# A fused transformer layer in fp32 on one NeuronCore: a larger ring for the attention values, and three more slots whose product with the values is made one slot later

## The chip, the cores and the metric

The kernel runs on one NeuronCore of a Trainium2 chip. TensorE (PE in the profile; its weight loads are PEld) multiplies matrices, VectorE (DVE), ScalarE (ACT) and GpSimd (POOL) do the elementwise work, SyncE (SP) starts DMAs. The metric is the device time of one execution in microseconds, lower is better. A difference of less than about 0.5% (5.2 us here) can't be told from no change.

## The reference

One layer over 2048 tokens of width 512: attention with 16 heads of 32, then a mixture of experts with a shared expert, both with a residual and a layer norm behind. The change lies in the attention:

```python
qkv = (x @ w_qkv).reshape(B, S, 3, H, D)
q, k, v = qkv[:, :, 0], qkv[:, :, 1], qkv[:, :, 2]
q, k = unit_norm(q), unit_norm(k)                 # per head
q, k = rope(q), rope(k)                           # every second head
logits = einsum('bshd,bthd->bhst', q, k) * q_gain
attn = softmax(where(causal, logits, min))
y = einsum('bhst,bthd->bshd', attn, v) @ w_out
```

## The kernel before

The heads are taken in 4 groups of 4. A group has 4 chunks of 512 queries; chunk i needs the key tiles (128 keys each) 0 to 4i+3, so a group is 40 **slots**, one per pair of a query chunk and a key tile (4, 8, 12 and 16 of them, so chunk 3 has the slots 24 to 39). `ORDER` is the order of the key tiles within a chunk.

For each slot, PE computes the transposed scores of the 4 heads (`pe_scores`, L1516, in two halves of two heads), ACT takes the exponential in two halves (`act_exp`, L1663, into a ring of 4 buffers, or into `key_sum` for the first slot of a chunk that is summed on DVE), and PE multiplies the exponentials with the values (`pe_values`, L1566). The values of slot n are normally multiplied behind the scores of slot n+1. The column sums of the softmax come from PE for some slots (L1563, a product with ones), for the others DVE adds the exponentials into `key_sum` (L1788). GpSimd sets the masked part of diagonal tiles to zero (L1545); the chunk's later operations wait for that.

The queries, keys and values of the next group are made within the same slots: `pe_project` (L1480, twelve matmuls per token tile, into one bank of PSUM that all of them share), three copies on ACT out of that bank (`act_copy_qkv`: queries and keys L1624, their squares L1627, values L1631), on DVE and GpSimd the norms and the rotation (L1739 to L1772), on PE the turning into the layout for the scores (`pe_turn`, L1494), then DMAs. Tables fix the slot of each: `PROJECT_AT` puts the four tiles of the next group's first chunk in the slots 25, 26, 27 and 28 and those of the second in 31, 33, 36 and 37; the norms of the first chunk stand in slot 28, its rotation in slot 29, the turning of its queries in slot 32. Groups 0, 1 and 2 have a next group.

Each engine runs its own program in order and waits on semaphores. Three waits matter here. The projection of a tile waits until ACT has copied the tile before it (`qkv_copied`). In VectorE's program the additions start behind the product of the chunk's first summed slot (slot 25 in chunk 3), and the norms and the rotation stand behind the additions of the slots 26, 27 and 28:

```python
def dve_add_keys(g, slot):
    wait_exponents(nc.vector, g, slot)
    nc.vector.wait_ge(pv_done, SLOTS * g + first_added(g, i) + 1)
```

and the turning waits for the rotation:

```python
def pe_turn(g, c, which):
    if which == 0:
        nc.tensor.wait_ge(q_roped, 2 * (C + 1))
```

A slot in `HELD` that carries a projection skips the product of the slot before it; the next slot then makes two, behind its own scores, projection and turning. In the kernel before these are the slots 1, 3, 5, 9, 11, 33 and 37. The values of all 16 key tiles of a group lie in `v_sb`; a tile is overwritten for the next group once the last product with it is done, for which ACT waits on `pv_done` before the copy of L1631.

Of the kernel before, what the change touches and what calls it, by code (L numbers as in the profile page):

```python
# [27 lines left out]
F32 = mybir.dt.float32  # L28
# [8 lines left out]
P = 128  # L37
T, D = 2048, 512
NT, KC = T // P, D // P
HEADS, HD = 16, 32  # L40
HG = 4
NG = HEADS // HG
CH = 512
NC, TPC = T // CH, CH // P
# [10 lines left out]
SLOTS = STEP_AT[-1]  # L55
# [44 lines left out]
def direct_of(g):  # L100

    return DIRECT_LAST if isinstance(g, int) and g == NG - 1 else DIRECT
# [6 lines left out]
def work_at(table, slot, g):  # L109

    at, at_first = table
    if g == 0:
        for (c, part), n in at_first.items():
            if n == slot:
                yield 0, c, part
    else:
        for (c, part), n in at.items():
            if n == slot:
                yield g, c, part
    if g + 1 < NG:  # L120
        for (c, part), n in at.items():
            if n == slot - SLOTS:
                yield g + 1, c, part
# [3 lines left out]
TURN, STACK = (TURN_AT, TURN_FIRST), (STACK_AT, STACK_FIRST)  # L127


HELD = {1, 3, 5, 9, 11, 33, 37}  # L130


def held(g, slot):

    return slot in HELD and any(True for _ in work_at(PROJECT, slot, g))


def step_of(slot):

    i = max(n for n in range(NC) if STEP_AT[n] <= slot)  # L140
    return i, ORDER[i][slot - STEP_AT[i]]


def slot_of_key(i, j):

    return STEP_AT[i] + ORDER[i].index(j)
# [7 lines left out]
def build(nc, x, x_across, w_qkv, w_out, q_gain, gate_w, w_gate, w_up, w_down, sw_gate, sw_up, sw_down,  # L154
          rope_cos, rope_sin, numbers, out):
    with ExitStack() as ctx:
        def sem(name):
            return ctx.enter_context(nc.semaphore(name))
# [5 lines left out]
        def at(name, offset, shape, dt):  # L164
            size = int(np.prod(shape[1:])) * (2 if dt == BF16 else 4)
            assert BASE + offset + size <= TOP, (name, offset, size)
            return nc.alloc_sbuf_tensor_at(name, shape, dt, offset=BASE + offset)
# [5 lines left out]
        k_stack = at("k_stack", 65536, [P, HG, T], F32R)  # L173
        q_stack = at("q_stack", 98304, [P, 2, HG, CH], F32R)
        v_sb = at("v_sb", 114688, [P, NT, P], F32)
        wqkv_h = at("wqkv_h", 122880, [P, KC, 3 * P], F32R)
        wqkv_l = at("wqkv_l", 129024, [P, KC, 3 * P], F32R)
        probs = at("probs", 135168, [P, 4, HG, CH], F32)
# [45 lines left out]
        qkv_done, qkv_copied = sem("qkv_done"), sem("qkv_copied")  # L224
# [6 lines left out]
        scores_ready, exp_done, pv_done = sem("scores_ready"), sem("exp_done"), sem("pv_done")  # L231
# [1101 lines left out]
        def later(g):  # L1333

            return not isinstance(g, int) or g > 0
# [17 lines left out]
        def is_first(g, slot):  # L1353

            return slot not in direct_of(g) and slot == first_added(g, step_of(slot)[0])

        def exponents(g, slot):

            return key_sum[:] if is_first(g, slot) else probs[:, slot % 4]

        def qkv_bank(n):

            return scores[:, 1, n % 3, :] if n < EARLY and n % 3 < 2 else qkv_ps
# [168 lines left out]
        def wait_exponents(engine, g, slot):  # L1532

            if is_selected(slot):
                engine.wait_ge(masked, selects(g, slot))
            else:
                engine.wait_ge(exp_done, 2 * (SLOTS * g + slot) + 2)

        def pool_mask(g, slot):
# [5 lines left out]
            nc.gpsimd.affine_select(out=block, in_=block, compare_op=ALU.is_ge, fill=0.0, base=0,  # L1545
                                    pattern=[[0, HG], [1, P]], channel_multiplier=-1).then_inc(masked, 1)

        def pe_values(g, slot):
            i, j = step_of(slot)
            n, step = SLOTS * g + slot, NC * g + i  # L1550
            if i in ADDING and slot == STEP_AT[i + 1] - 1:
                pe_sums(g, i)
            wait_exponents(nc.tensor, g, slot)
            if slot == STEP_AT[i] and (later(g) or i):
                nc.tensor.wait_ge(y_copied, step)
            lo = max(0, (j - TPC * i) * P)
            last = STEP_AT[i + 1] - 1
            if slot in direct_of(g):
                first = min(direct_of(g) & set(range(STEP_AT[i], STEP_AT[i + 1]))) == slot
                if first and (later(g) or i):  # L1560
                    nc.tensor.wait_ge(sums_read, step)
                for h in range(HG):
                    nc.tensor.matmul(sums_ps[HD * h:HD * (h + 1), lo:CH], ones[:], exponents(g, slot)[:, h, lo:CH],  # L1563
                                     start=first, stop=(slot == last))
            for h in range(HG):
                mm = nc.tensor.matmul(y_ps[HD * h:HD * (h + 1), lo:CH],  # L1566
                                      v_sb[:, j, HD * h:HD * (h + 1)], exponents(g, slot)[:, h, lo:CH],
                                      start=(slot == STEP_AT[i]), stop=(slot == last))
            mm.then_inc(pv_done, 1)

        def pe_sums(g, i):

            nc.tensor.wait_ge(sum_dve, added(g, STEP_AT[i + 1] - 1))
            for h in range(HG):
                mm = nc.tensor.matmul(sums_ps[HD * h:HD * (h + 1), :], ones[:], key_sum[:, h, :],
                                      start=False, stop=(STEP_AT[i + 1] - 1 not in direct_of(g)))
            mm.then_inc(sums_done, 1)

        @block.tensor
        def _(pe):  # L1580
            pe.wait_ge(consts_ready, 1)
            for kind, n in OPENING:
                if kind == "p":
                    pe_project(0, n // TPC, n % TPC)
                else:
                    pe_turn(0, n // 2, n % 2)
            def group(g):
                for slot in range(SLOTS):
                    pe_scores(g, slot)
                    for work in work_at(PROJECT, slot, g):  # L1590
                        pe_project(*work)
                    for work in work_at(TURN, slot, g):
                        pe_turn(*work)
                    if held(g, slot):
                        continue
                    if slot and held(g, slot - 1):
                        pe_values(g, slot - 2)
                    if slot or later(g):
                        pe_values(g if slot else g - 1, (slot - 1) % SLOTS)

            each_group(pe, group)
            pe_values(NG - 1, SLOTS - 1)
            tail_tensor(pe)


        def squares_of(g, c):

            return (squares, squares_second, squares_third, squares)[c] if not later(g) else squares
# [5 lines left out]
        def act_copy_qkv(g, c, tt):  # L1614
            C = NC * g + c
            n = 4 * C + tt
            nc.scalar.wait_ge(qkv_done, n + 1)
            if tt == 0 and (later(g) or c >= 2):
                nc.scalar.wait_ge(turned, 2 * (C - 1))
            if tt == 0 and c == 0:  # L1620
                nc.scalar.wait_ge(w_high, g + 1)
                nc.scalar.wait_ge(w_low, g + 1)
            rows = qkv_bank(n)[:, 0:2 * P].rearrange("p (w h d) -> p w h d", w=2, h=HG)
            nc.scalar.copy(qk[c % 2][:, :, tt], rows)  # L1624
            if tt == 0 and (later(g) or c == 3):
                nc.scalar.wait_ge(norm_steps, 13 * (C - 1) + 1)
            nc.scalar.activation(squares_of(g, c)[:, :, tt], rows, ACT.Square)  # L1627
            if later(g):

                nc.scalar.wait_ge(pv_done, SLOTS * (g - 1) + slot_of_key(3, TPC * c + tt) + 1)  # L1630
            nc.scalar.copy(v_sb[:, TPC * c + tt, :], qkv_bank(n)[:, 2 * P:3 * P]).then_inc(qkv_copied, 1)  # L1631

        def act_turn_high(g, c, which):
            C = NC * g + c
# [32 lines left out]
        def _(act):  # L1667
            for kind, n in OPENING_HIGH:
                if kind == "x":
                    act_x_high(n)  # L1670
                elif kind == "p":
                    act_copy_qkv(0, n // TPC, n % TPC)
                else:
                    act_turn_high(0, n // 2, n % 2)
# [262 lines left out]
```

## Time and profile before

| | us |
|---|---|
| median of 3 runs | 1042.02 |
| lowest, highest | 1039.82, 1044.28 |
| the profiled execution | 1046.05 |
| its span from the first to the last instruction | 1044.3 |

The profile is of that one execution. PE is busy for 1004.7 us of the span, DVE for 653.0, ACT for 546.7 and POOL for 377.0. The attention takes the span up to about 535 us; slots 25 to 33 of group 0 start at about 114 us, those of group 1 at 241 us and of group 2 at 368 us. Times below are counted from the start of the span, and where a slot is named without its group, the times are those of group 1. A start in the timeline is that of the first of the merged instructions, and the brackets give the engine's idle time before it and what ended it.

### The profile page before, as it was taken

To read this page: it belongs to the slowest core of one execution; us is meant where nothing else is said; L and a number is where in the kernel's file an instruction comes from. 1 tells how busy PE (TensorE), PEld (TensorE's weight loads), DVE (VectorE), ACT (ScalarE), POOL (GpSimd) and SP (SyncE) were. 2 spreads that over 40 slices of the span, in tenths; PEclk is the share of its full clock that TensorE was granted. 3 is DMA by queue.
4 is the path that set the end of the run, shared out by engine and by line. 5 is a ranking of instruction groups with operands and counts; after the bars stand their busy time and mean duration, and the time that the engine had idled before them with its cause. 6 is when DMAs were issued, how large, how long until landed. Compare 5 with 4: busy or idle time off the path is not lost.

```text
span 1044.3 us, 17512 instructions
## 1 busy us (share of the span) xinstructions
PE 1004.7 (96%) x5935; PEld 728.6 (70%) x5935; DVE 653.0 (63%) x1139; ACT 546.7 (52%) x905; POOL 377.0 (36%) x312
## 2 busy tenths in 40 slices
PE   7799999999999999999999999899999999999996
PEld 7554656636666456664367778789999999998875
DVE  5578695896948968498679666343333343424776
ACT  4477786787857877668846632223333333321213
POOL 0232132311323113231633107553476666524431
PEclk9799999999999999999999999999999999999999
DMA  6554514552444624328146206483555553414433
GB/s 203 152 141 130 165 49 124 162 152 91 113 121 131 180 86 118 113 60 251 42 125 188 77 30 239 182 256 113 169 169 164 153 177 120 141 52 122 141 111 121
DMA packets 116540, 141.89 MB, mean 136 GB/s; under 512 B 10352, under 2 KB 74096, under 8 KB 116464
## 3 DMA queue, kind: packets, MB, share of 16 engines
q1 hardware_dynamic: 84272, 103.88, 33.6%
q10 hardware_dynamic: 27072, 20.20, 6.1%
q0 software_dynamic: 5120, 16.78, 5.0%
q8 instruction: 51, 0.84, 0.4%
q14 instruction: 25, 0.20, 0.1%
HBM read 84.72 MB, written 56.10 MB: 135 GB/s over the span
## 4 chain that ended last, share of the span: by engine, by line
PE 74%; DVE 11%; ACT 6%; DMA 3%; issue 2%; POOL 2%; another core or an unknown queue 1%; SPq 0%; DVEq 0%; ACTq 0%
PE scores L631 14%; PE scores L1516 10%; PE bank L1480 8%; PE bank L619 8%; PE bank L1566 8%; PE scores L691 8%; PE bank L736 5%; ACT probs L1663 4%; PE scores L539 4%; DVE key_sum L1788 4%; PE bank L1563 3%; PE scores L1480 2%; DMA q_stack<-turn_scratch 2%; DVE x L1161 1%; PE scores L599 1%
## 5 line engine op out<-in xcount | busy, mean ns | idle before, releaser
L1663 ACT ACTIVATE probs<-scores,shift_now 128x1024 f32<-128x1024 f32 (+3 forms) x296 | 273.6, 978 | 79.9 <-PE scores L1516 58.4
L1788 DVE TENSOR_TENSOR key_sum<-key_sum,probs 128x2048 f32<-128x2048 f32 (+1 forms) x96 | 205.2, 2138 | 51.4 <-PE bank L1566 19.5
L1516 PEld LDWEIGHTS scores<-q_stack,k_stack 96*128 96x128 f32 x640 | 103.0, 190 | 125.5 <-ACT probs L1663 67.6
L1516 PE MATMUL scores<-q_stack,k_stack 96*128 96x512 f32 (+3 forms) x640 | 183.1, 399 | 7.5 <-ACT probs L1663 3.2
L1566 PE MATMUL bank<-probs,v_sb 128*32 128x512 f32 (+3 forms) x1184 | 135.9, 533 | 0.0
L631 PE MATMUL scores<-ffn_w,xt_h 128*128 (+1 forms) x608 | 125.0, 327 | 0.0
L1041 DVE TENSOR_TENSOR ht_l<-scores,ht_h 128x256 fp32r<-128x256 f32 x39 | 16.6, 425 | 141.4 <-ACT ht_h L824 141.4
L631 PEld LDWEIGHTS scores<-ffn_w,xt_h 128*128 128x128 f32 x608 | 101.0, 189 | 3.5
L1260 POOL TENSOR_TENSOR ffn_w<-raw,ones 128x1408 fp32r<-128x1408 f32 (+4 forms) x32 | 64.1, 2014 | 101.9 <-PE bank L619 79.4
L1545 POOL TENSOR_SCALAR_AFFINE_SELECT probs<-probs 128x512 f32<-128x512 f32 x40 | 42.5, 1069 | 144.3 <-ACT probs L1663 144.3
L691 PE MATMUL scores<-x1T_h,ffn_w 128*128 128x512 f32 x352 | 90.8, 394 | 3.0 <-DVE silu L1077 3.0
L1264 POOL TENSOR_TENSOR ffn_w<-raw,ffn_w 128x1408 fp32r<-128x1408 f32 (+3 forms) x31 | 80.3, 2598 | 1.9
L691 PEld LDWEIGHTS scores<-x1T_h,ffn_w 128*128 128x128 f32 x352 | 66.1, 190 | 17.3 <-DVE silu L1077 3.8
L878 ACT CAST hid_h<-silu 128x512 fp32r<-128x512 f32 (+1 forms) x24 | 14.9, 620 | 111.1 <-DVE silu L1077 99.6
L619 PE MATMUL bank<-ffn_w,ht_h 128*128 (+2 forms) x234 | 67.5, 397 | 0.4 <-issue 0.4
L1566 PEld LDWEIGHTS bank<-probs,v_sb 128*32 128x32 f32 x1184 | 29.7, 109 | 47.2 <-issue 39.7
L631 PE MATMUL scores<-ffn_w,xt_l 128*128 (+1 forms) x304 | 60.9, 322 | 0.0
L831 ACT COPY y_tile<-bank 128x512 f32<-128x512 f32 x39 | 22.9, 587 | 69.6 <-PE bank L619 61.8
L736 PE MATMUL bank<-ffn_w,hid_h 128*128 128x512 f32 x176 | 54.7, 394 | 2.0 <-DVE x L1129 1.3
L1766 POOL TENSOR_TENSOR rope_prod<-qk_even,sin 128x128 f32<-128x128 f32 x8 | 4.4, 554 | 136.6 <-DVE qk_even L1755 136.6
L1324 POOL DMA_INDIRECT extra<-y_sorted,place_int x32 | 33.1, 1034 | 56.0 <-DMA y_sorted<-y_tile 22.0
L809 ACT CAST xt_h<-scores 128x512 fp32r<-128x512 f32 x38 | 22.3, 586 | 54.8 <-DVE scores L1030 30.3
(249 smaller groups left out, 1791.0 us busy)
## 6 DMA issues: line engine op xcount, KB each, us to landing
q_stack<-turn_scratch SPq DMA_DIRECT2D x48, 256.0 KB, 3.9
k_stack<-turn_scratch SPq DMA_DIRECT2D x48, 256.0 KB, 4.3
x_sorted<-zeros SPq DMA_DIRECT2D x39, 256.0 KB, 3.4
y_sorted<-y_tile ACTq DMA_DIRECT2D x39, 256.0 KB, 3.5
x_tile<-x_sorted ACTq DMA_DIRECT2D x148, 64.0 KB, 2.0
turn_scratch<-turned_h SPq DMA_DIRECT2D x32, 256.0 KB, 2.0
turn_scratch<-turned_l SPq DMA_DIRECT2D x32, 256.0 KB, 2.0
raw<-w_gate SPq DMA_DIRECT2D x8, 704.0 KB, 5.0
```

The source lines that it names most:

```text
L619: mm = nc.tensor.matmul(out_tile[:], hs[0:kn, k, :], moving(slots[j - 1], DOWN + (low * 3 + k) * D, D, kn), start=(m == 0 and k == 0), sto ...
L631: mm = nc.tensor.matmul(to[:, 0:FH], xs[:, k, :], moving(slot, first + (low * KC + k) * FH, FH), start=(m == 0 and k == 0), stop=(m == 2 a ...
L691: mm = nc.tensor.matmul(scores[:, which, n % 2, :], stationary(half, slot, which, low, k, hc), xs[:, k, c * CH:(c + 1) * CH], start=(m == ...
L736: mm = nc.tensor.matmul(bank[n % 2][:], hs[:, k, tt * P:(tt + 1) * P], shared_down(half, slot, low, k), start=(k == 0 and hs is hid_h and ...
L1260: last = nc.gpsimd.tensor_tensor(high, src, one, ALU.mult)
L1264: last = nc.gpsimd.tensor_tensor(low, src, high.bitcast(F32), ALU.subtract)
L1480: mm = nc.tensor.matmul(qkv_bank(n)[:, 0:3 * P], xs[:, k, tok], ws[:, k, :], start=(m == 0 and k == 0), stop=(m == 2 and k == KC - 1))
L1516: mm = nc.tensor.matmul(scores[:, p, hh, lo:CH], k_stack[0:3 * HD, h, j * P:(j + 1) * P], q_stack[0:3 * HD, i % 2, h, lo:CH], start=True, ...
L1545: nc.gpsimd.affine_select(out=block, in_=block, compare_op=ALU.is_ge, fill=0.0, base=0, pattern=[[0, HG], [1, P]], channel_multiplier=-1). ...
L1566: mm = nc.tensor.matmul(y_ps[HD * h:HD * (h + 1), lo:CH], v_sb[:, j, HD * h:HD * (h + 1)], exponents(g, slot)[:, h, lo:CH], start=(slot == ...
L1663: nc.scalar.activation(exponents(g, slot)[:, 2 * p:2 * p + 2, lo:CH], scores[:, p, :, lo:CH], ACT.Exp, bias=shift_now[:, p:p + 1]).then_in ...
L1788: nc.vector.tensor_tensor(key_sum[:, :, lo:CH], key_sum[:, :, lo:CH], probs[:, slot % 4, :, lo:CH], ALU.add).then_inc(sum_dve, 1)
```

## The change

The values get a ring of 20 tiles: the 16 of `v_sb` and 4 in two new pieces of SBUF. Tile t of group g lies in place (16 g + t) mod 20, and the copy waits for the product that last used that place, 20 tiles earlier. `HELD` gets the slots 26, 28 and 31: the product of slot 25 moves from slot 26 to slot 27, that of slot 27 from 28 to 29, and that of slot 30 from 31 to 32. This concerns groups 0, 1 and 2.

```diff
-HELD = {1, 3, 5, 9, 11, 33, 37}
+V_RING = NT + 4
+HELD = {1, 3, 5, 9, 11, 26, 28, 31, 33, 37}
...
+        v_more = [at("v_more0", 203776, [P, 2, P], F32), at("v_more1", 205824, [P, 2, P], F32)]
...
+        def v_of(g, t):
+
+            n = (NT * g + t) % V_RING
+            return v_sb[:, n] if n < NT else v_more[(n - NT) // 2][:, n % 2]
...
-                                      v_sb[:, j, HD * h:HD * (h + 1)], exponents(g, slot)[:, h, lo:CH],
+                                      v_of(g, j)[:, HD * h:HD * (h + 1)], exponents(g, slot)[:, h, lo:CH],
...
-                nc.scalar.wait_ge(pv_done, SLOTS * (g - 1) + slot_of_key(3, TPC * c + tt) + 1)
-            nc.scalar.copy(v_sb[:, TPC * c + tt, :], qkv_bank(n)[:, 2 * P:3 * P]).then_inc(qkv_copied, 1)
+                gone = NT * g + TPC * c + tt - V_RING
+                if gone >= 0:
+                    nc.scalar.wait_ge(pv_done, SLOTS * (gone // NT) + slot_of_key(3, gone % NT) + 1)
+            nc.scalar.copy(v_of(g, TPC * c + tt), qkv_bank(n)[:, 2 * P:3 * P]).then_inc(qkv_copied, 1)
```

PE's program in slots 26 to 28 of group 1 before, from the scores of slot 26 to the product of slot 27 (`wqkv` rows are a projection, the product of slot 25 reads `key_sum`):

```order
L1516 MATMUL scores<-q_stack,k_stack 128x512 x4
L1480 MATMUL bank<-wqkv_h,xT_h 128x384 x4
L1480 MATMUL bank<-wqkv_h,xT_l 128x384 x4
L1480 MATMUL bank<-wqkv_l,xT_h 128x384 x4
L1566 MATMUL bank<-key_sum,v_sb 32x512 x4
L1516 MATMUL scores<-q_stack,k_stack 128x512 x4
L1480 MATMUL bank<-wqkv_h,xT_h 128x384 x4
L1480 MATMUL bank<-wqkv_h,xT_l 128x384 x4
L1480 MATMUL bank<-wqkv_l,xT_h 128x384 x4
L1566 MATMUL bank<-probs,v_sb 32x512 x4
```

and the same place now:

```order
L1518 MATMUL scores<-q_stack,k_stack 128x512 x4
L1482 MATMUL bank<-wqkv_h,xT_h 128x384 x4
L1482 MATMUL bank<-wqkv_h,xT_l 128x384 x4
L1482 MATMUL bank<-wqkv_l,xT_h 128x384 x4
L1518 MATMUL scores<-q_stack,k_stack 128x512 x4
L1482 MATMUL bank<-wqkv_h,xT_h 128x384 x4
L1482 MATMUL bank<-wqkv_h,xT_l 128x384 x4
L1482 MATMUL bank<-wqkv_l,xT_h 128x384 x4
L1573 MATMUL bank<-key_sum,v_more_55 32x512 x4
L1573 MATMUL bank<-probs,v_more_56 32x512 x4
```

The product of slot 25 now stands behind the scores and the projection of slot 27, next to the product of slot 26. The second place is on PE too, from the last part of the projection of slot 31 to the scores of slot 33, before (L1494 is the turning of the next group's queries):

```order
L1480 MATMUL bank<-wqkv_l,xT_h 128x384 x4
L1566 MATMUL bank<-probs,v_sb 32x512 x4
L1516 MATMUL scores<-q_stack,k_stack 128x512 x4
L1494 MATMUL bank<-ident,qk_even 128x128 x4
L1566 MATMUL bank<-probs,v_sb 32x512 x4
L1516 MATMUL scores<-q_stack,k_stack 128x384 x4
```

and now:

```order
L1482 MATMUL bank<-wqkv_l,xT_h 128x384 x4
L1518 MATMUL scores<-q_stack,k_stack 128x512 x4
L1496 MATMUL bank<-ident,qk_even 128x128 x4
L1573 MATMUL bank<-probs,v_sb 32x512 x8
L1518 MATMUL scores<-q_stack,k_stack 128x384 x4
```

The product of slot 30 has moved from the place before the scores of slot 32 to the place behind the turning, next to the product of slot 31 (x8 is both). The programs of DVE, POOL and SP keep their order; ACT's too, with other addresses for the copied values.

## Rows read from the trace of the kernel before

**Rows 1.** The page's first part: busy time, share of span, instructions.

```profile
PE 1004.7 (96%) x5935; PEld 728.6 (70%) x5935; DVE 653.0 (63%) x1139; ACT 546.7 (52%) x905; POOL 377.0 (36%) x312
```

**Rows 2.** Stretch, length, then busy PE, PEld, DVE, ACT, POOL; PEclk, DMA share, GB/s.

```profile
241.00:298.00 57.00, 56.37 (x377) 35.02 (x367) 43.22 (x61) 41.93 (x64) 16.35 (x17) 1.00 0.31 85
```

**Rows 3.** Timeline, slots 26 and 27: start, length, engine, line, operation.

```profile
246.91 1.19 PE L1516 MATMUL scores<-q_stack,k_stack 96*128 96x512 f32 x4
...
247.94 0.87 PE L1480 MATMUL bank<-wqkv_h,xT_h 128*128 128x384 f32 x4
...
250.15 1.06 PE L1566 MATMUL bank<-key_sum,v_sb 128*32 128x512 f32 x8
...
251.14 1.19 PE L1516 MATMUL scores<-q_stack,k_stack 96*128 96x512 f32 x4
```

**Rows 4.** ACT idle before all values copies (us, times); ACT's timeline, exponentials of slot 27.

```profile
  PE bank L1566: 8.1, 15
...
251.99 2.12 ACT L1663 ACTIVATE probs<-scores,shift_now 128x1024 f32<-128x1024 f32 x2 [0.45 <-PE scores L1516]
```

**Rows 5.** PE's timeline: scores of slot 10 (9 is held), joint product, scores of 11.

```profile
200.72 1.08 PE L1516 MATMUL scores<-q_stack,k_stack 96*128 96x512 f32 x4
...
204.07 1.71 PE L1566 MATMUL bank<-probs,v_sb 128*32 128x512 f32 x16
205.71 0.66 PE L1516 MATMUL scores<-q_stack,k_stack 96*128 96x128 f32 x4
```

**Rows 6.** VectorE's timeline: additions of slots 26 to 28, rotation's end, two joined additions.

```profile
251.34 2.29 DVE L1788 TENSOR_TENSOR key_sum<-key_sum,probs 128x2048 f32<-128x2048 f32 x1 [6.68 <-PE bank L1566]
254.15 2.29 DVE L1788 TENSOR_TENSOR key_sum<-key_sum,probs 128x2048 f32<-128x2048 f32 x1 [0.52 <-ACT probs L1663]
258.38 2.29 DVE L1788 TENSOR_TENSOR key_sum<-key_sum,probs 128x2048 f32<-128x2048 f32 x1 [1.94 <-ACT probs L1663]
...
268.08 0.28 DVE L1772 TENSOR_TENSOR qk_even<-qk_even,rope_prod 128x128 f32<-128x128 f32 x1
...
281.86 4.71 DVE L1788 TENSOR_TENSOR key_sum<-key_sum,probs 128x2048 f32<-128x2048 f32 x2
```

**Rows 7.** PE's timeline from slot 32's turning to slot 33's sums; an earlier turning.

```profile
269.54 0.60 PE L1494 MATMUL bank<-ident,qk_even 128*128 128x128 f32 x4
270.07 1.07 PE L1566 MATMUL bank<-probs,v_sb 128*32 128x512 f32 x8
271.07 1.08 PE L1516 MATMUL scores<-q_stack,k_stack 96*128 96x384 f32 x4
271.99 0.88 PE L1480 MATMUL bank<-wqkv_h,xT_h 128*128 128x384 f32 x4
...
274.09 1.08 PE L1516 MATMUL scores<-q_stack,k_stack 96*128 96x512 f32 x4
275.10 1.06 PE L1566 MATMUL bank<-probs,v_sb 128*32 128x512 f32 x8
276.26 0.85 PE L1563 MATMUL bank<-probs,ones 128*32 128x384 f32 x8
...
196.65 0.42 PEld L1494 LDWEIGHTS bank<-ident,qk_even 128*128 128x128 f32 x4 [0.20 <-DVE qk_even L1772]
```

**Rows 8.** GpSimd's masks: all 40 (ns, least, median, most), and slot 33's.

```profile
L1545 POOL TENSOR_SCALAR_AFFINE_SELECT probs<-probs x40: 624/637/2598, 48.4 to 521.1; 128x512 f32<-128x512 f32 x40
...
273.62 2.59 POOL L1545 TENSOR_SCALAR_AFFINE_SELECT probs<-probs 128x512 f32<-128x512 f32 x1 [2.48 <-ACT probs L1663]
```

**Rows 9.** Two long waits of PE, and the stretches with the clock behind them.

```profile
309.44 1.20 PE L1516 MATMUL scores<-q_stack,k_stack 96*128 96x512 f32 x4 [1.28 <-DMA q_stack<-turn_scratch]
...
298.00:368.00 70.00, 68.31 (x477) 39.42 (x479) 52.35 (x73) 51.09 (x78) 16.71 (x20) 1.00 0.54 155
...
675.42 2.03 PE L691 MATMUL scores<-x1T_h,ffn_w 128*128 128x512 f32 x4 [2.98 <-DVE silu L1077]
...
675.00:680.00 5.00, 4.58 (x12) 3.33 (x12) 3.49 (x6) 1.74 (x3) 0.00 (x0) 0.66 0.33 94
```

## The prediction

> **What bounds the kernel now.** I read the busy shares first. PE works 96% of the span [rows 1], and the three stretches in which slots are held anew (114 to 171, 241 to 298 and 368 to 425 us) all look like the one shown: PE 56.37 of 57.00 us, VectorE 43.22, ACT 41.93, at full granted clock [rows 2]. So PE's program, with all that it waits for, sets the pace here, and a wait for another engine that is longer than PE's 0.6 us of idleness would show in the end time.
>
> Then PE's timeline in the slots with projections. From the scores of slot 26 to those of slot 27 it is 251.14 - 246.91 = 4.23 us: 1.03 to the projection, 2.21 from there to the product with the values, 0.99 from that to the next scores [rows 3]. ACT needs 2.12 us for a slot's two exponentials [rows 4] and has time left over.
>
> Last, VectorE's timeline, as its additions start only when the product of slot 25 is done. They start at 251.34, 254.15 and 258.38, with 6.68, 0.52 and 1.94 us of idleness before them, and behind the third the norms and the rotation run without a pause to 268.08 + 0.28 = 268.36 [rows 6]. PE begins the turning that needs this rotation at 269.54 [rows 7]. So now the rotation is ready 1.18 us early.
>
> **The larger ring** by itself. ACT is idle for 8.1 us in 15 places before it copies values, that is 5 slots in 3 groups, and this goes to nothing. But after such a copy ACT still waits 0.45 us for the scores of the next slot [rows 4]; the copy is not what PE waits for. I cost it at 0. Were the cover gone, at most 0.45 us in each of the 15 places, 6.8 us, could be won. But the scores come from PE, which is busy then, so 0 stands. The four extra tiles are copied and read with the same shapes; no row shows the new addresses, and I take 0 for them too.
>
> **Holding slot 26.** The scores of slot 27 now follow the projection at once: a projection takes 274.09 - 271.99 = 2.10 us to the next scores where a slot is held [rows 7], against 2.21 to a product. So slot 27 starts at 246.91 + 1.03 + 2.10 = 250.04, 1.10 earlier. From scores behind a held slot over the next projection (with its wait for ACT's copy in it) to the two products it is 204.07 - 200.72 = 3.35 us [rows 5]. The product of slot 25 so starts at 250.04 + 3.35 = 253.39 instead of 250.15, 3.24 us later. The two products joined take 205.71 - 204.07 = 1.64 us, but the second there is three quarters as wide; two of full width lie between that and 2 x 0.99 = 1.98, and I take the middle, 1.81. Slot 28 starts at 255.20 instead of 251.14 + 4.23 = 255.37. PE has won 0.17 us.
>
> VectorE has lost more. Its first addition starts at 251.34 + 3.24 = 254.58. Additions that follow each other directly stand 4.71 - 2.29 = 2.42 us apart [rows 6], and the exponentials they need are there by then (those of slot 28 came at 258.38 even before). The third starts at 254.58 + 2 x 2.42 = 259.42 instead of 258.38, **1.04 us late**: of the 3.24 us, VectorE's 0.52 + 1.94 us of idleness cover all but 0.78, and 2 x 0.13 us between joined additions come on top. Norms and rotation shift by the same 1.04 and end at 269.40.
>
> **Holding 28 and 31.** Slot 28 to slot 29 is 1.03 + 2.10 us, so the scores of slot 29 come at 258.33 instead of 259.60, 1.27 early. In slots 30 and 31 the exponentials pace PE: those of slot 29 run from about 259.2 (0.85 us behind the scores, as in slot 27) to 261.3, of slot 30 from 262.0 to 264.1, and the second half of the scores of slot 31 has to wait for that. So the projection of slot 31 starts near 264.8, and the held scores of slot 32 near 266.9. About 267.9 PE comes to the turning, which stands before both products of slot 30 and 31. It waits there for the rotation, about 1.5 us, until 269.45 (a few hundredths behind 269.40; that this wait is real, a turning in slot 8 shows now with 0.20 us [rows 7]). Queued behind it are the two products and everything else on PE; ACT and VectorE wait for them in turn. The products start 0.53 us after the turning (270.07 - 269.54) and take 1.81, so the scores of slot 33 come at 271.79 instead of 271.07: **0.72 us late**. All that the holds won on PE before is spent in the wait.
>
> **Slot 33's mask.** Now PE starts the sums of slot 33 at 276.26, right behind GpSimd's mask, which took 2.59 us from 273.62 [rows 8]. The median mask takes 0.64, so it was held up for 1.95 us, most of an addition of 2.29 on VectorE; it came some 0.34 us too late to get in before that addition. After the change the mask comes 0.72 and the addition 1.04 us later, so it gains 0.32, which is on the edge. If it still misses, the sums move with the addition: 1.04 late. If it gets in, they follow the product of slot 32, at 275.10 + 0.72 and 1.81 - 0.99 = 0.82 us behind it, 276.64 or 0.38 late, the least I find. If its 0.64 us pushes the additions back whole, and the mask of slot 34 waits for the next one, it is 1.04 + 0.64 = 1.68, the most. I take 1.04, the row as it stands.
>
> Here the Trainium skill speaks against the change. SBUF — State Buffer, section "SBUF: two separate sides", says that VectorE and GpSimd share one pair of ports by an exclusive lock, held for a whole instruction, so that the loser is fully blocked. The trace agrees as far as GpSimd is the loser (2.59 against 0.64 us); that VectorE loses to a mask no row here shows. By the rule a mask that gets in would push the addition back whole, and the sum would be the upper end.
>
> **The sum.** Behind slot 33 PE is as good as always busy (0.63 us of idleness in the whole stretch [rows 2]), so the shift stays: 3 groups x 1.04 = **+3.1 us**, with 3 x 0.38 = +1.1 and 3 x 1.68 = +5.0 as ends. Made against the profiled execution that is 1046.05 + 3.1 = 1049.2; this execution lies 4.03 us above the median of the runs shown, so for the median I say 1042.02 + 3.1 = **1045.1**. About 0.5%, 5.2 us, is what a measurement can tell from no change, so this is a small loss that counts as the same.
>
> **Rivals.**
>
> A. The holds pay off. Per held slot PE saves 2.21 - 2.10 = 0.11 on the projection and 1.98 - 1.81 = 0.17 on the joint product, 0.28 us; nine places make 2.5 us, and the time 1039.5. The same comes out of the timeline if the turning doesn't wait: 267.9 + 0.53 + 1.81 = 270.24, 0.83 early, times 3. It needs the rotation 1.5 us sooner than I have it, by additions of 1.8 us or a product of slot 25 that ends sooner. Against it: the additions at 2.29 us each and the program order of VectorE. The Trainium skill (TensorEngine Tiling (Array Packing), section "Tiling Modes") says that a change of tiling mode drains TensorE, and every hold takes one change away; 2.21 against 2.10 agrees with that in sign, and by the rule alone A would be the forecast.
>
> B. Nothing moves. The mask gets in, the joint product is nearer to 1.64, and the group ends within 0.4 us of where it was: +0 to +1.1 us, say 1042.6. For it: the edge of 0.32 against 0.34; against it, that the joint product of rows 5 has a narrower second half.
>
> C. The new wait costs the clock. PE stood 2.98 us before 675.42, and the granted clock of the five us behind that was 0.66, a mix of 2.4 and 1.2 GHz, so that 0.34 x 5 = 1.7 us were lost [rows 9]. It stood 1.28 us before 309.44, and the clock of the stretch stayed at 1.00. My wait of 1.5 us is nearer to the second. If it is enough, each group loses 1.7 us more: 3 x (1.04 + 1.7) = +8.2, 1050.2, slower for certain. It decides once the wait before the turning comes near 3 us.
>
> **How the numbers follow.** Forecast 0.50 (its own range 1043.2 to 1047.0), B 0.25, A 0.14, C 0.11. Faster by over 0.5% needs twice what A gives, and comes mostly from the scatter of the runs: 0.07. Slower takes C and the top of the forecast: 0.15. The same: 0.78. The range reaches from A, less half a us for the scatter of the runs (1039.82 to 1044.28), 1039.0, to the forecast's upper end with 2 us for it, 1049.0. C lies outside.
>
> **What would show it.** Right: the scores of slot 27 about 1.1 us earlier; the first addition some 3.2 us later with no idleness before the next two; PE idle for about 1.5 us before the turning of slot 32 with VectorE's rotation as the releaser, three times; no idle time of ACT before its values copies; the scores of slot 33 0.4 to 1 us late; the clock still at 1.00. Wrong: no wait before that turning (A), a mask of slot 33 of 0.64 us (the lower end or B), a clock below 1.00 between 240 and 300 us (C). A difference that arises outside slots 25 to 39 of groups 0 to 2 would make the whole reading wrong.

## The result, and the profile after

The changed kernel takes 1044.61 us (median of 13 runs, 1042.29 to 1049.47), the kernel before 1041.20 (13 runs, 1039.32 to 1044.28). The ratio is 1.0036 with a 95% interval from 1.0027 to 1.0046: slower by about 3.75 us by the ratio (3.41 between the medians), below the 0.5% that counted as a difference here, but clear of zero.

The profiled execution doesn't show this in its total: 1044.22 us with a span of 1042.5, against 1046.05 and 1044.3 before. The profile of before holds an event that the other executions don't: the wait of 2.98 us at 675.42 and the lowered clock behind it [rows 9]. From the first matmul of the routing (L651, in the changed kernel L653) to the first of the routed experts (L631, L633) that execution took 121.5 us, all later profiles 115.9 to 116.4, the one of the changed kernel among them. So the two spans can't be compared as wholes. What can be is a **distance**: from the scores of slot 24 to those of the next group's slot 0, for the groups 0, 1 and 2. Before it is 54.72, 54.42 and 54.41 us, after 56.03, 55.74 and 55.71: +1.31, +1.32 and +1.30, or 3.93 us together. That is the measured loss, and it lies where the change is: from slot 0 to slot 24 no group changes by more than 0.2 us.

First the busy times, from the page and from the windows of the three stretches (columns as in [rows 1, 2]):

```profile
PE 999.5 (96%) x5935; PEld 729.2 (70%) x5935; DVE 654.7 (63%) x1139; ACT 545.3 (52%) x905; POOL 370.6 (36%) x312
...
114.00:171.00 57.00, 54.39 (x376) 34.33 (x369) 41.78 (x59) 40.64 (x63) 13.79 (x14) 1.00 0.32 89
241.00:298.00 57.00, 54.27 (x366) 33.74 (x368) 41.94 (x57) 40.35 (x62) 12.82 (x13) 1.00 0.33 93
368.00:425.00 57.00, 54.30 (x366) 34.12 (x365) 41.85 (x56) 40.30 (x63) 12.83 (x10) 1.00 0.33 95
```

PE was busy for 56.37 us of the middle stretch before [rows 2], now for 54.27. The clock is 1.00 in all three, so PE is not slower; it stands. Where it stands is in its waits over the whole span (line, what it waited for: us in total, times, longest):

```profile
PE bank L1496 <- DVE qk_even L1781: 4.3, 3, 1.4
...
PE bank L1573 <- POOL probs L1547: 2.4, 3, 0.8
```

Two waits, each three times; PE had neither of them in the kernel before: one before the turning at slot 32, for VectorE's rotation, and one before the product of slot 34, for GpSimd's mask. PE's timeline of group 1, from slot 26 on, shows both (start, length, engine, line, operation; idle time before it and what ended it):

```profile
248.45 1.20 PE L1518 MATMUL scores<-q_stack,k_stack 96*128 96x512 f32 x4
...
251.59 1.08 PE L1518 MATMUL scores<-q_stack,k_stack 96*128 96x512 f32 x4
...
254.95 1.06 PE L1573 MATMUL bank<-key_sum,v_more 128*32 128x512 f32 x8
255.83 1.04 PE L1573 MATMUL bank<-probs,v_more 128*32 128x512 f32 x8
256.80 1.20 PE L1518 MATMUL scores<-q_stack,k_stack 96*128 96x512 f32 x4
...
268.51 1.08 PE L1518 MATMUL scores<-q_stack,k_stack 96*128 96x512 f32 x4
271.01 0.66 PE L1496 MATMUL bank<-ident,qk_even 128*128 128x128 f32 x4 [1.42 <-DVE qk_even L1781]
271.60 1.92 PE L1573 MATMUL bank<-probs,v_sb 128*32 128x512 f32 x16
273.45 0.98 PE L1518 MATMUL scores<-q_stack,k_stack 96*128 96x384 f32 x4
...
278.25 0.83 PE L1570 MATMUL bank<-probs,ones 128*32 128x384 f32 x8
...
282.09 1.06 PE L1573 MATMUL bank<-probs,v_sb 128*32 128x512 f32 x8 [0.80 <-POOL probs L1547]
283.09 1.21 PE L1518 MATMUL scores<-q_stack,k_stack 96*128 96x512 f32 x4
```

Slot 26 starts 1.54 us later in this execution than in [rows 3], because group 0 has already lost its part; so I count from the start of slot 26's scores. The product of slot 25 comes 6.50 us behind it (3.24 before), the scores of slot 33 25.00 (24.16), the sums of slot 33 29.80 (29.35), the scores of slot 36 34.64 (33.34).

VectorE and GpSimd in the same stretch (the fourth row is the last of the three additions by itself):

```profile
256.14 7.14 DVE L1797 TENSOR_TENSOR key_sum<-key_sum,probs 128x2048 f32<-128x2048 f32 x3 [9.94 <-PE bank L1573]
...
270.68 0.28 DVE L1781 TENSOR_TENSOR qk_even<-qk_even,rope_prod 128x128 f32<-128x128 f32 x1
270.88 7.86 DVE L1797 TENSOR_TENSOR key_sum<-key_sum,probs 128x2048 f32<-128x2048 f32 x3
...
276.01 2.73 DVE L1797 TENSOR_TENSOR key_sum<-key_sum,probs 128x2048 f32<-128x2048 f32 x1
```

```profile
275.96 0.64 POOL L1547 TENSOR_SCALAR_AFFINE_SELECT probs<-probs 128x512 f32<-128x512 f32 x1 [2.24 <-ACT probs L1672]
279.46 2.57 POOL L1547 TENSOR_SCALAR_AFFINE_SELECT probs<-probs 128x512 f32<-128x512 f32 x1 [2.87 <-ACT probs L1672]
```

The three additions of the slots 26 to 28 now run joined, and the rotation ends at 270.96, 22.51 us behind slot 26 against 21.45 [rows 3, 6]: 1.06 us late. The mask of slot 33, held up before [rows 8], gets in 0.05 us ahead of the third addition behind the rotation; before, it came 0.20 us too late for it (273.62 against 273.42). The mask of slot 34 was held up before too, for 1.82 - 0.64 = 1.18 us, and is now held up for 1.93. These are the rows of before that answer to it, of VectorE, GpSimd and PE (the additions behind the rotation and the third by itself, the mask of slot 34, the product of slot 34, which waited for nothing):

```profile
268.28 7.43 DVE L1788 TENSOR_TENSOR key_sum<-key_sum,probs 128x2048 f32<-128x2048 f32 x3
...
273.42 2.29 DVE L1788 TENSOR_TENSOR key_sum<-key_sum,probs 128x2048 f32<-128x2048 f32 x1
```

```profile
277.19 1.82 POOL L1545 TENSOR_SCALAR_AFFINE_SELECT probs<-probs 128x512 f32<-128x512 f32 x1 [0.98 <-ACT probs L1663]
```

```profile
279.25 1.07 PE L1566 MATMUL bank<-probs,v_sb 128*32 128x512 f32 x8
```

From them the loss of a group adds up. The mask of slot 34 ended 277.19 + 1.82 - 246.91 = 32.10 us behind slot 26 before, and ends 279.46 + 2.57 - 248.45 = 33.58 behind it now: 1.48 late, which is the late rotation (1.06) and the additions that take 7.86 - 7.43 = 0.43 us more. PE came to the product of slot 34 0.24 us behind that mask before; now it stands ready, and starts 0.06 behind it. So the loss is 1.48 - 0.18 = 1.30 us.

### The profile page after: what moved, and what is told of

It reads as the page before. It is cut to its first block, busy times and chain, and to the rows that moved or that the text cites. A ratio compares the mean times of both kernels' runs of the same rounds, so it can differ in the third digit from the quotient of the medians.

```text
span 1042.5 us, 17512 instructions
## 1 busy us (share of the span) xinstructions
PE 999.5 (96%) x5935; PEld 729.2 (70%) x5935; DVE 654.7 (63%) x1139; ACT 545.3 (52%) x905; POOL 370.6 (36%) x312
## 4 chain that ended last, share of the span: by engine, by line
PE 73%; DVE 14%; ACT 5%; DMA 3%; issue 2%; POOL 2%; SPq 0%; DVEq 0%; ACTq 0%
PE scores L633 14%; PE scores L1518 9%; PE scores L693 8%; PE bank L1482 8%; PE bank L621 8%; PE bank L1573 7%; DVE key_sum L1797 6%; PE bank L738 5%; PE scores L541 4%; ACT probs L1672 4%; PE bank L1570 3%; PE scores L1482 2%; DVE x L1163 1%; DMA q_stack<-turn_scratch 1%; PE scores L601 1%
## 5 line engine op out<-in xcount | busy, mean ns | idle before, releaser
L633 PE MATMUL scores<-ffn_w,xt_h 128*128 (+1 forms) x608 | 125.0, 327 | 0.0
L1573 PE MATMUL bank<-probs,v_sb 128*32 128x512 f32 (+3 forms) x920 | 104.4, 530 | 2.4 <-POOL probs L1547 2.4
L633 PEld LDWEIGHTS scores<-ffn_w,xt_h 128*128 128x128 f32 x608 | 101.1, 189 | 3.4
L1547 POOL TENSOR_SCALAR_AFFINE_SELECT probs<-probs 128x512 f32<-128x512 f32 x40 | 38.6, 970 | 152.2 <-ACT probs L1672 152.2
L633 PE MATMUL scores<-ffn_w,xt_l 128*128 (+1 forms) x304 | 60.9, 322 | 0.0
L1573 PEld LDWEIGHTS bank<-probs,v_sb 128*32 128x32 f32 x920 | 23.7, 109 | 40.8 <-issue 33.0
```

The costliest lines, as they stand in the source:

```text
L633: mm = nc.tensor.matmul(to[:, 0:FH], xs[:, k, :], moving(slot, first + (low * KC + k) * FH, FH), start=(m == 0 and k == 0), stop=(m == 2 a ...
L1573: mm = nc.tensor.matmul(y_ps[HD * h:HD * (h + 1), lo:CH], v_of(g, j)[:, HD * h:HD * (h + 1)], exponents(g, slot)[:, h, lo:CH], start=(slot ...
```

## The experiments

The theory: the 1.3 us are two steps in a row. First, hold 26 makes the rotation late, and hold 31 brings PE to the turning early, with one more product behind the turning instead of ahead of it. Then comes a **swap** at the masks: slot 33's gets in and pushes the additions back, and slot 34's is held up longer. Rivals: the ring costs something; each hold has a price of its own, and they add up; the lost time is that of the joint products. All distances below are for the groups 0, 1 and 2. Most edits are one line of the changed kernel.

**Ring alone, and each hold alone.**

```diff
-HELD = {1, 3, 5, 9, 11, 26, 28, 31, 33, 37}
+HELD = {1, 3, 5, 9, 11, 33, 37}        # ring alone
+HELD = {1, 3, 5, 9, 11, 26, 33, 37}    # 26 alone
+HELD = {1, 3, 5, 9, 11, 28, 33, 37}    # 28 alone
+HELD = {1, 3, 5, 9, 11, 31, 33, 37}    # 31 alone
```

> Ring of 20 with the old held slots. Measure in the trace: from the scores of slot 26 to the scores of the next group's slot 0, 46.16 us in the kernel before, 47.47 in the changed one. My theory (holding 26 delays VectorE's additions and so the rotation; holding 31 puts a product behind the turning that waits for it; the ring itself is free): 46.16, no change in time; ACT's idle time before values copies gone. Rival ring (the new addresses or the moved copies cost): 47.47, +3.9 us. Rival switches (each held slot costs or wins the same by itself, 0.44 us): 46.16.

> Ring of 20, of the three only slot 26 held. My theory: the additions start 3.2 us late and the rotation ends 1.04 us late, but PE comes to the turning only when it is ready, with one product behind it, so nothing is lost there, and the mask of slot 33 gets in before an addition: 45.7 to 46.2 us for the distance, -1.4 to 0 us in all. Rival delay (the late additions alone are the loss): 47.2 to 47.5, +3 to +4 us. Rival switches: 46.6, +1.3 us.

> Ring of 20, of the three only slot 28 held. My theory: the additions are not delayed, PE reaches the turning 0.4 to 0.9 us sooner and finds the rotation ready, the mask of slot 33 gets in: 45.2 to 45.8 us for the distance, -3 to -1 us in all. Rival delay: 46.16, no change. Rival switches: 46.6, +1.3 us.

> Ring of 20, of the three only slot 31 held. My theory: PE reaches the turning 1.1 us sooner, just as the rotation is ready, and then has two products behind it: scores of slot 33 0.2 us earlier, and the mask of slot 33 on the edge of getting in: 45.6 to 46.2 us for the distance, -1.7 to 0 us. Rival delay: 46.16, no change. Rival switches: 46.6, +1.3 us.

Measured, against 1040.02 us for the kernel before on the same chip (its median there and below differs a little from chip to chip):

| | us | ratio (95%) | distances |
|---|---|---|---|
| ring alone | 1040.46 | 1.0002 (0.9993 to 1.0011) | 54.72, 54.45, 54.44 |
| 26 alone | 1039.55 | 0.9991 (0.9983 to 1.0000) | 54.32, 54.28, 54.03 |
| 28 alone | 1041.08 | 1.0004 (0.9996 to 1.0013) | 54.89, 54.63, 54.54 |
| 31 alone | 1040.81 | 1.0008 (0.9998 to 1.0017) | 54.96, 54.65, 54.63 |

The ring is free: ACT's idle time before the copies of values (8.1 us before [rows 4]) is gone, and no distance moves by more than 0.03. Hold 26 alone even wins 0.14 to 0.40, although its rotation is as late as in the changed kernel: without hold 31 PE comes to the turning no earlier than the rotation. My expectation for 28 and 31, a small gain, missed: both lose 0.13 to 0.24. GpSimd's masks say why. Of 31 alone, and then of 26 alone:

```profile
272.04 0.64 POOL L1547 TENSOR_SCALAR_AFFINE_SELECT probs<-probs 128x512 f32<-128x512 f32 x1 [2.22 <-ACT probs L1672]
275.54 2.57 POOL L1547 TENSOR_SCALAR_AFFINE_SELECT probs<-probs 128x512 f32<-128x512 f32 x1 [2.87 <-ACT probs L1672]
```

```profile
271.72 1.11 POOL L1547 TENSOR_SCALAR_AFFINE_SELECT probs<-probs 128x512 f32<-128x512 f32 x1 [1.53 <-ACT probs L1672]
275.05 0.64 POOL L1547 TENSOR_SCALAR_AFFINE_SELECT probs<-probs 128x512 f32<-128x512 f32 x1 [2.22 <-ACT probs L1672]
```

In 31 alone the mask of slot 33 comes before the third addition and pushes it back, and the mask of slot 34 then meets the next one; PE waits 0.79 us for it (0.74 in 28 alone). In 26 alone the additions are later, the mask of slot 33 waits a little for the second to end, and the mask of slot 34 fits.

**Pairs.**

```diff
+HELD = {1, 3, 5, 9, 11, 26, 28, 33, 37}    # 26 and 28
+HELD = {1, 3, 5, 9, 11, 26, 31, 33, 37}    # 26 and 31
+HELD = {1, 3, 5, 9, 11, 28, 31, 33, 37}    # 28 and 31
```

> Ring of 20, slots 26 and 28 held, 31 not. Measure: scores of slot 24 to scores of the next group's slot 0 in groups 0, 1, 2; before 54.72, 54.42, 54.41; changed kernel 56.03, 55.74, 55.71; 26 alone -0.4, -0.14, -0.38 against before; 28 alone +0.17, +1.01, +0.13; 31 alone +0.24, +0.23, +0.22. My theory (PE must arrive early AND have the product of slot 30 behind the turning for the late rotation to cost): PE waits 0.3 to 0.6 us before the turning of slot 32 but has one product behind it, so it ends as with 26 alone: -0.5 to -0.2 us per group. Rival additive (each held slot brings its own share): -0.2 us. Rival delay (a late rotation that PE waits for is the loss): +0.8 to +1.3 us.

> Ring of 20, slots 26 and 31 held, 28 not. My theory: the rotation is 1.08 us late, PE waits about 1 us for it, two products stand behind the turning, and slot 34's mask meets an addition: the whole loss of the changed kernel without slot 28, +1.2 to +1.4 us per group. Rival additive: -0.2 us. Rival delay: +0.8 to +1.3.

> The changed kernel without the hold in front of slot 26: holds in front of 28 and 31 alone, 20 tiles. Distance from slot 24's scores to the next group's slot 0: before 54.72, 54.42, 54.41 us; 28 alone 54.89, 55.43, 54.54; 31 alone 54.96, 54.65, 54.63; 26 with 31 56.03, 55.73, 55.72. Theory (26 makes the rotation late, 31 puts its end behind the time at which TensorE wants to turn; without 26 only the masks change places): the rotation ends 29.4 to 29.6 us after slot 24 as before, TensorE waits under 0.6 us at the turning, slot 33's mask takes 0.64 us and slot 34's 2.5 us; 54.9, 54.6, 54.6, which is 0.1 to 0.4 above before; whole kernel +0.5 to +1.5 us. Rival (hold 31 is dear beside any other hold): 55.7 and more, whole kernel +3 to +4. Rival (prices add up): 55.1, 54.8, 54.8, near the theory's upper end.

| | us, before | ratio (95%) | distances |
|---|---|---|---|
| 26 and 28 | 1038.68, 1040.16 | 0.9992 (0.9982 to 1.0002) | 54.33, 54.04, 54.02 |
| 26 and 31 | 1043.09, 1040.16 | 1.0035 (1.0022 to 1.0048) | 56.03, 55.73, 55.72 |
| 28 and 31 | 1040.67, 1039.87 | 1.0004 (0.9994 to 1.0013) | 54.96, 54.67, 54.67 |

(The 55.43 and the +1.01 quoted there for 28 alone were a misreading of one row; it is 54.63, or +0.21.) All eight combinations of the three holds are now measured, and the loss of 1.3 us is there exactly where 26 and 31 stand together, with or without 28. Prices that add up are refuted: 26 alone is -0.31 us on average, 31 alone +0.23, the pair +1.31. The joint products by themselves are not the loss either: 26 and 28 has two of them and gains. PE at the turning, in the pair 26 and 31, in 28 and 31, and in 26 and 28:

```profile
269.53 0.66 PE L1496 MATMUL bank<-ident,qk_even 128*128 128x128 f32 x4 [1.08 <-DVE qk_even L1781]
```

```profile
268.44 0.66 PE L1496 MATMUL bank<-ident,qk_even 128*128 128x128 f32 x4 [0.23 <-DVE qk_even L1781]
```

```profile
268.39 0.66 PE L1496 MATMUL bank<-ident,qk_even 128*128 128x128 f32 x4 [0.22 <-DVE qk_even L1781]
```

In the pair 28 and 31 the rotation is on time (29.71 us behind slot 24 as before), PE stands 0.23 us, and what is left of the loss is the swap at the masks. In 26 and 28 the rotation is as late as in the changed kernel (30.79 us behind slot 24, 30.78 there), and PE stands 0.22 us for it, less than the 0.3 to 0.6 expected; but the product of slot 30 is done by then, and the group gains. So a late rotation that PE waits for is not yet the loss. 26 and 28 is the best of the eight, 0.39 us a group; its total can't be told from the kernel before.

**The late rotation taken away: the exponentials of slot 24 start `key_sum`** in the changed kernel, and slot 25 is multiplied directly, so that VectorE's additions wait for a product that is made earlier.

```diff
-DIRECT = {0, 1, 2, 3, 4, 12, 16, 23, 24, 33, 37, 38, 39}
+DIRECT = {0, 1, 2, 3, 4, 12, 16, 23, 25, 33, 37, 38, 39}
```

> The changed kernel, but slot 24 instead of slot 25 starts key_sum (and slot 25 instead of 24 has its sums made on PE), so VectorE's additions no longer wait for the held product of slot 25. My theory: rotation on time again (within 0.3 us of before), no wait of more than 0.4 us before the turning of slot 32, and what is left is the swap of the masks: +0.1 to +0.5 us per group against before, 0.8 to 1.2 less than in the changed kernel. Rival switches or held slots as such: +1.3 us as in the changed kernel.

1043.15 against 1040.16 us, ratio 1.0037 (1.0025 to 1.0050), distances 55.92, 55.48, 55.47: missed. PE's wait at the turning did fall to 0.25 us, but the swap itself held up the slots 25 to 28 by 0.93 us (slot 28 is 17.55 us behind slot 24 instead of 16.62; two waits for ACT), and the rotation was still 0.83 us later from slot 24 than before. So this run doesn't separate the theory from its rivals. It does show that a short wait at the turning is no proof of a gain: PE had lost the time ahead of it.

**The swapped mask taken away: slot 34 masked by products on PE**, in the changed kernel and with the holds 28 and 31 alone.

```diff
-MASK_BY_PRODUCT = {7, 20, 21, 22, 38, 39}
+MASK_BY_PRODUCT = {7, 20, 21, 22, 34, 38, 39}
```

> The changed kernel, with the mask of slot 34 made by four small matmuls on PE (as for slots 38 and 39) instead of by GpSimd. My theory: the 1.4 us wait before the turning stays, PE's wait of 0.8 us before the product of slot 34 goes, and the matmuls cost 0.3 to 0.4 us: +0.7 to +1.0 us per group against before. Rival (the masks have no part in it): the matmuls come on top, +1.6 us.

> Holds in front of 28 and 31 alone, 20 tiles, and the mask of slot 34 made by products on TensorE, as slots 7, 20 to 22, 38 and 39 have it, so that GpSimd's mask of slot 34 is gone. Theory (what 28 and 31 cost is that slot 34's mask is held up by an addition where slot 33's was before): the wait of 0.7 to 0.8 us before the product of slot 34 is gone, the masking products cost 0.1 to 0.3 us, distance from slot 24 to the next group's slot 0 is 54.2 to 54.5, 54.0 to 54.3, 54.0 to 54.3, which is 0.1 to 0.5 below before; the last group pays 0.2 to 0.4 for its masking products without such a wait; whole kernel -1 to +0.5 us against before. Rival (the 0.2 to 0.3 us are the held products' own): 54.9 to 55.2, whole kernel +1 to +2.

| | us, before | ratio (95%) | distances |
|---|---|---|---|
| changed kernel, mask 34 on PE | 1044.77, 1040.16 | 1.0055 (1.0042 to 1.0068) | 55.47, 55.18, 55.15 |
| 28 and 31, mask 34 on PE | 1041.49, 1039.87 | 1.0014 (1.0005 to 1.0023) | 54.41, 54.13, 54.11 |

The distances are as expected. Each falls by 0.54 to 0.56 us against the same kernel with the mask on GpSimd, the wait at slot 34 is gone, and that of 1.40 at the turning stays. So of the 1.31 us some 0.75 remain without the swap. In these 0.75 stands the price of the masking products, some 0.32 us (the scores of slot 35 come 39.80 us behind slot 24, 39.48 in the changed kernel); the late turning is thus some 0.43 of the 1.31, and the swap the rest. With the rotation on time too the loss turns into a gain of 0.3. The totals missed, and the profiles show time lost outside these slots. PE in the last group of the second kernel, and the windows around it:

```profile
434.95 1.26 PE L1518 MATMUL scores<-q_stack,k_stack 96*128 96x512 f32 x4 [1.93 <-DMA q_stack<-turn_scratch]
```

```profile
430.00:435.00 5.00, 3.07 (x20) 2.79 (x18) 0.69 (x1) 3.00 (x6) 0.64 (x1) 1.00 0.66 173
435.00:440.00 5.00, 5.00 (x38) 2.39 (x39) 0.27 (x1) 2.39 (x3) 0.00 (x0) 0.66 0.67 201
```

The queries for slot 4 come late, PE stands, and the clock is down behind it; from that group's slot 0 to the output projection it is 116.6 us, and 118.3 in the first kernel (wait 2.33), against 113.0 in the changed kernel. The transfer of `turned_l` in front of these queries took 4.1 and 4.4 us to land there, 2.0 in the changed kernel. Why, no run here settles, and each kernel has one profile only.

**The wait at the turning taken away: both turnings one slot later** in the changed kernel.

```diff
-TURN_AT = {(0, 0): -8, (0, 1): -5, ...}
+TURN_AT = {(0, 0): -7, (0, 1): -4, ...}
```

> The changed kernel with the two turnings that stand at slots 32 and 35 of a group (the next group's first halves) one slot later, at 33 and 36. Distance from slot 24's scores to the next group's slot 0, first three groups: before 54.72, 54.42, 54.41 us, changed 56.03, 55.74, 55.71. Theory (the 1.31 us are the late rotation in front of a turning that has no slack, and what follows from it at the masks): TensorE's wait of 1.42 us before the turning falls under 0.2, slot 33's scores follow slot 32's by some 3 us instead of 4.94, and 0.9 to 1.8 us of each group are won back: 54.2 to 55.1. Whether the masks of slots 33 and 34 fit between VectorE's additions then decides inside that range. Whole kernel 1038 to 1042 against 1041 for the kernel before. Rival (the loss is the held slots' own, by elements added or by the joint products): 56.0, 55.7, 55.7 as now, the wait gone but its time lost elsewhere before slot 36; whole kernel 1044 to 1045. Rival (any turning later makes the next group's slot 0 late, since its halves come later): over 56.

1050.93 against 1039.87 us, ratio 1.0107 (1.0091 to 1.0123), distances 56.01, 56.31 and 57.24: the theory's number missed, and its second rival came true. PE around slot 33 of group 1, and at the start of the next group:

```profile
268.78 1.08 PE L1518 MATMUL scores<-q_stack,k_stack 96*128 96x512 f32 x4
...
271.65 0.97 PE L1518 MATMUL scores<-q_stack,k_stack 96*128 96x384 f32 x4
...
274.56 0.60 PE L1496 MATMUL bank<-ident,qk_even 128*128 128x128 f32 x4
```

```profile
296.76 1.16 PE L1518 MATMUL scores<-q_stack,k_stack 96*128 96x512 f32 x4 [2.42 <-issue]
```

Inside the group the theory holds. There is no wait at the turning, slot 33 comes 2.87 us behind slot 32 instead of 4.94, the masks take 1.12 and 0.64 us, and the last scores of slot 39 stand 52.34 us behind slot 24, against 54.26 in the changed kernel and 52.94 before. So without the two waits this point comes 1.9 us earlier than in the changed kernel, and the three holds win 0.6. But in SP's program the transfers of the next group's queries and keys stand behind the store of the second turning: they start now 47.37 us behind slot 24, 45.24 in the changed kernel. PE then stands 2.42 us at the new slot 0, with a lower clock behind it (0.82 from 295 to 300, between the levels of 1.2 and 2.4 GHz). The profile names no releaser for this wait; the last of those transfers, issued by 290.7 with 5.9 us to landing in the median, fit it. The three distances hold 6.0 us of the 11; the rest lies behind these waits, where the groups 1, 2 and 3 take 73.49, 74.21 and 75.03 us from slot 0 to slot 24, for 72.28, 72.95 and 72.34 before. The turning can't just be moved to where its rotation is ready: what it releases has no slack of that size.

## Why the prediction was right

The sign, the mechanism and nearly the size were as forecast: +3.1 us predicted, +3.75 (2.8 to 4.8) measured, 3.93 in the distances. The time, 1044.61 for 1045.1, lies below the forecast although the sum was too small, since the median of three runs that it was added to is 0.82 above that of 13. By its steps, counted from the scores of slot 26:

| step | predicted | measured |
|---|---|---|
| the ring alone | 0 | 0 (0.02 us a group) |
| slot 27 | 3.13 | 3.14 |
| product of slot 25 | 6.48 | 6.50 |
| two joint products, to the next scores | 1.81 | 1.85 |
| rotation late by | 1.04 | 1.06 |
| PE's wait at the turning | 1.5 | 1.42 |
| scores of slot 33 late by | 0.72 | 0.84 |
| sums of slot 33 late by | 0.38 to 1.68, taken 1.04 | 0.45 |
| the group late by | 1.04 | 1.31 |

Up to the turning every term came out within 0.1 us. All of it rests on one reading: that the rotation had 1.18 us of slack, that VectorE's 2.46 us of idleness could not cover a delay of 3.24, and that PE would come early.

The term that was mis-sized is **slot 33's mask**. I took the row as it stood, a mask that still misses and moves with the addition, for 1.04 a group. It was on the edge, as the prediction says, and fell to the other side by 0.05 us: the mask got in and took 0.64 us, which the prediction had named as a sign against itself, and the sums of slot 33 came only 0.45 late, near the lower end. But the lower end was no end for the group. What I had put at the upper end happened as well: the mask that got in pushed an addition back, the mask of slot 34 was held up longer, and PE, which the sum took to be as good as always busy behind slot 33, stood 0.80 us for it. That cost the rest, to 1.31. So 1.04 lies near 1.31 in part by luck: it was worked out for a mask that misses, and that did not happen. The upper end itself (1.68) was too far by two terms: the additions were pushed back by 0.43 us and not by the whole 0.64, and the product of slot 34 had 0.24 us to spare behind its mask, of which 0.18 went.

The Trainium skill's rule of the exclusive lock (SBUF — State Buffer, section "SBUF: two separate sides") named the direction: by it a mask that gets in holds the addition up. The trace agrees in that and not in the whole length: the additions behind the rotation took 7.43 us before and 7.86 with the mask of slot 33 among them, 0.43 more for a mask of 0.64, and all of it is in the third (2.29 and 2.73). The 7.14 of the slots 26 to 28 is no measure for it, since the additions behind the rotation also run beside GpSimd's last step of the rotation, before and after (before, 2.50 us from 268.64).

The rivals: A (the holds pay off) failed at the point that the prediction named, the rotation, and is right for 26 and 28 without 31, with 0.39 us a group for two holds, 0.19 each against the 0.28 estimated. (The prediction counts one change of tiling mode that a hold takes away; by PE's order in the change it is two, one into the products and one back. No run shows what such a change costs by itself.) B (nothing moves) had the right fate for the mask and the wrong one for the group. C (the clock) didn't come: 1.00 behind all three waits of 1.42 us. But its condition, a wait near 3 us, was too far off: in the run with both turnings one slot later the clock fell behind a wait of 1.84 us (below).

## What to carry to other kernels

When an engine that is busy 96% of the time gets ahead, look at once for the next thing that it waits for: the gain of three holds went into a wait for a rotation that one of these holds had itself made late, and only the eight combinations showed that it took two of them. Where an instruction of one engine holds up one of another, as the additions and the masks do here, follow a shift to the next instruction that they contest, not only to the one that the profile shows as held up: the collision that cost PE time moved one slot on. And before an instruction is moved to where its input is ready, count the slack of what it releases.

## What the runs showed of the hardware

PE's granted clock stayed at 1.00, its level of 2.4 GHz, behind a wait of 1.67 us in the kernel with the ring alone (PE's timeline, then the windows there) and one of 1.69 with 28 alone. It fell towards 1.2 GHz behind a wait of 1.84 us, at the end of group 0 with both turnings one slot later (shown last), and behind those of 1.93 and 2.42 (shown above), 2.33 and 2.98 [rows 9]:

```profile
309.11 1.20 PE L1518 MATMUL scores<-q_stack,k_stack 96*128 96x512 f32 x4 [1.67 <-DMA q_stack<-turn_scratch]
```

```profile
308.00:313.00 5.00, 3.89 (x40) 2.29 (x41) 1.42 (x3) 3.10 (x5) 0.00 (x0) 1.00 0.60 196
313.00:318.00 5.00, 5.00 (x38) 3.31 (x40) 3.28 (x7) 4.66 (x7) 0.00 (x0) 1.00 0.98 264
```

```profile
166.96 1.17 PE L1518 MATMUL scores<-q_stack,k_stack 96*128 96x512 f32 x4 [1.84 <-issue]
```

```profile
165.00:170.00 5.00, 3.16 (x28) 1.64 (x28) 3.34 (x7) 2.12 (x2) 3.00 (x7) 0.85 0.19 50
170.00:175.00 5.00, 4.93 (x37) 4.37 (x30) 2.37 (x4) 2.90 (x7) 1.44 (x2) 0.81 0.16 56
```

These are single places with different work around them, and no run varied the wait alone. What it means for a reader: a wait can cost nearly as much again behind it. Behind the one of 1.93 us the window of 5 us stood at 0.66, which by the reckoning of rival C is 1.7 us; behind the one of 1.67 the clock took nothing. The second thing is how exact the slots are: the same three holds cost 1.31, 1.32 and 1.30 us in three groups, so that differences of 0.2 us in a kernel of 1040 could be read from the distances, where the totals scatter by several us (1042.29 to 1049.47 for the changed kernel).
